# Expert results written to their token's place, and the attention mask applied by GpSimd

## The diff under test

The mask matmuls of ps_ks are gone; GpSimd instead clears the probabilities outside the band after the exponential, by four affine selects a round. `probs` has four slots in place of two, and the product with V, the inverse of its sums and the normalising come one round later. The rows of rows_in grow by two columns, the expert that the token ranked first (coded) and twice the token's number. From these VectorE works out for each row of a tile the place `2 * token + which`; GpSimd writes each tile's rows there by four indirect DMAs, in place of ScalarE's one plain store. A row that holds no token goes to a place of its own behind the others. The combine reads rows_out by one plain 512 KB load a chunk, issued by SyncE. rows_in is preset by one copy from DRAM (`blank`) in place of 20 stores of zeros.

```diff
@@ -346,7 +345,8 @@
                     dve.wait_ge(pe_out, i)
-                    nc.vector.tensor_copy(m.XB[:, bass.ds((i - 2) * CH, CH)], ps_ht[p][:]).then_inc(dve_h, 1)
+                    nc.vector.tensor_copy(m.xs[:, bass.ds((i - 2) * KT, KT), 0:D],
+                                          ps_ht[p][:].rearrange("p (k f) -> p k f", k=KT)).then_inc(dve_h, 1)
                 if last and mode == LAST:
...
@@ -504,14 +504,14 @@
         q_st, k_st = sb("q_st", [P, 2, 4, S], F32R), sb("k_st", [P, 2, 4, S], F32R)
-        probs = sb("probs", [P, 2, 2, 2 * KEYS])
+        probs = sb("probs", [P, 4, 2, 2 * KEYS])
         mx, mx_high = sb("mx", [P, 2, 4, 2]), sb("mx_high", [P, 2, 4, 2], F32R)
...
             "dve_mx", "dve_mh", "dve_m", "dve_q2", "dve_high", "dve_hl", "dve_on", "dve_x"))
-        act_st, act_p, act_ln, act_inv, act_op, pool_v, cleared = (sem(k) for k in (
-            "act_st", "act_p", "act_ln", "act_inv", "act_op", "pool_v", "cleared"))
+        act_st, act_p, act_ln, act_inv, act_op, pool_v, pool_p, pool_go, cleared = (sem(k) for k in (
+            "act_st", "act_p", "act_ln", "act_inv", "act_op", "pool_v", "pool_p", "pool_go", "cleared"))
         block = ctx.enter_context(nc.Block())
...
@@ -537,19 +537,19 @@
         def _(pe):
-            pe.sem_inc(pe_pv, 1)
+            pe.sem_inc(pe_pv, 3)
...
-            def score(ps, left, right, p, r, jj, t):
+            def score(ps, left, right, p, r, jj, t, start):
...
                 return nc.tensor.matmul(ps[:, jj, t * KEYS:(t + 1) * KEYS], left[rows, p, r // 2, t * P:(t + 1) * P],
-                                        right[rows, p, r // 2, t * WINDOW:t * WINDOW + KEYS], start=False, stop=(t == 1),
+                                        right[rows, p, r // 2, t * WINDOW:t * WINDOW + KEYS], start=start, stop=(t == 1),
                                         skip_group_check=True)
...
@@ -559,7 +559,6 @@
                     pe.wait_ge(act_p, R * (i - 1) + r)
-                    masked(ps_ks)
                 if q and r % 2 == 0:
...
@@ -567,10 +566,10 @@
                         for jj in range(2):
-                            mm_q = score(ps_qs, q_st, k_st, p, r, jj, t)
+                            mm_q = score(ps_qs, q_st, k_st, p, r, jj, t, False)
                     if k:
                         for jj in range(2):
-                            mm_k = score(ps_ks, k_st, q_st, 1 - p, other(r), jj, t)
+                            mm_k = score(ps_ks, k_st, q_st, 1 - p, other(r), jj, t, t == 0)
                 if q:
...
@@ -578,7 +577,7 @@
-                pe.wait_ge(act_p, R * i + r + 1)
+                pe.wait_ge(pool_p, R * i + r + 1)
                 if r == 0:
...
@@ -587,7 +586,7 @@
                     for jj in range(2):
-                        pr = probs[:, r % 2, jj, t * KEYS:(t + 1) * KEYS]
+                        pr = probs[:, r % 4, jj, t * KEYS:(t + 1) * KEYS]
                         v, s = v_rows.start + 32 * jj, sum_rows.start + 32 * jj
...
@@ -618,10 +617,10 @@
                         scores_round(i, p, r, q, k)
-                    if r and k:
-                        pv_round(i - 1, 1 - p, r - 1)
-                    if r == 0 and o:
-                        pv_round(i - 2, p, R - 1)
+                    if r >= 2 and k:
+                        pv_round(i - 1, 1 - p, r - 2)
+                    if r < 2 and o:
+                        pv_round(i - 2, p, R - 2 + r)
                     if r == 1 and q and k:
...
@@ -658,12 +657,8 @@
         def _(sp):
-            step = P * ZEROS // D
-            for first in range(0, ROWS, step):
-                rows = m.rows_in[first:min(first + step, ROWS), :]
-                n = (min(first + step, ROWS) - first) * D // P
-                sp.dma_start(rows.rearrange("(p k) f -> p (k f)", p=P), m.zeros[:, 0:n]).then_inc(cleared, 16)
-            sp.wait_ge(cleared, -(-ROWS // step) * 16)
+            sp.dma_start(m.rows_in[:, :], m.dram["blank"]).then_inc(cleared, 16)
+            sp.wait_ge(cleared, 16)
...
@@ -679,7 +674,7 @@
                 v_rows, sum_rows = places(r)
-                act.wait_ge(pe_pv, n + 2)
+                act.wait_ge(pe_pv, n + 4)
                 nc.scalar.activation(den_ln[v_rows, :], ps_pv[sum_rows, r % 2, 0:S], ACT.Ln).then_inc(act_ln, 1)
...
@@ -689,11 +684,11 @@
                         act.wait_ge(pe_pv, R * (i - 1) + r)
-                        nc.scalar.activation(probs[:, r % 2, :, :], ps_ks[:, :, 0:2 * KEYS], ACT.Exp).then_inc(act_p, 1)
-                    if r and k:
-                        inverse(i - 1, r - 1)
-                    if r == 0 and o:
-                        inverse(i - 2, R - 1)
+                        nc.scalar.activation(probs[:, r % 4, :, :], ps_ks[:, :, 0:2 * KEYS], ACT.Exp).then_inc(act_p, 1)
+                    if r >= 2 and k:
+                        inverse(i - 1, r - 2)
+                    if r < 2 and o:
+                        inverse(i - 2, R - 2 + r)
                     if r == 4 and o:
...
@@ -716,12 +711,32 @@
+            def keep(slot, cols, pattern, base, sign):
+
+                n = cols.stop - cols.start
+                return nc.gpsimd.affine_select(probs[:, slot, :, cols], probs[:, slot, :, cols], [[0, 2], [pattern, n]],
+                                               ALU.is_ge, 0.0, base=base, channel_multiplier=sign)
+
+            def near(i, r):
+
+                pool.wait_ge(act_p, R * i + r + 1)
+                pool.sem_inc(pool_go, 1)
+                keep(r % 4, slice(0, WINDOW), 1, WINDOW, -1)
+                keep(r % 4, slice(WINDOW, KEYS), -1, 0, 1)
+                keep(r % 4, slice(KEYS, KEYS + P), 1, 0, -1)
+                keep(r % 4, slice(KEYS + P, 2 * KEYS), -1, 0, 1).then_inc(pool_p, 1)
+
+            def turn(i, p, q=True, k=True, o=True, s=True):
+                for r in range(R):
+                    if k:
+                        near(i - 1, r)
+                    if r == 3 and q and o:
+                        pool.wait_ge(pe_pv, R * (i - 1) + 3)
+                        v_copy(i, p)
+
             v_copy(0, 0)
             v_copy(1, 1)
-            with pool.Fori(2, B - 1, 2) as b:
-                for k in range(2):
-                    pool.wait_ge(pe_pv, R * (b + k) - R + 1)
-                    v_copy(b + k, k)
+            turns(pool, turn)
...
@@ -770,10 +785,10 @@
                         maximum(i, r)
-                    if k and r:
-                        normalise(i - 1, 1 - p, r - 1)
-                    if r == 0 and o:
-                        normalise(i - 2, p, R - 1)
+                    if k and r >= 2:
+                        normalise(i - 1, 1 - p, r - 2)
+                    if r < 2 and o:
+                        normalise(i - 2, p, R - 2 + r)
                     if r == 2 and s:
...
@@ -862,6 +877,7 @@
             pick(logits, first)
+            nc.vector.tensor_scalar(m.xs[:, :, D], inv[:], -1.0, float(E), ALU.mult, ALU.add)
             nc.vector.tensor_tensor(work[:], logits[:], over(red), ALU.subtract).then_inc(exp_in, 1)
...
@@ -899,8 +915,9 @@
                                          ends[:].unsqueeze(1).broadcast_to([P, NTILES, E]), ALU.is_ge))
-            then(nc.vector.tensor_reduce(of_tile[:], passed[:, :, 0:E - 1], AX.X, ALU.add))
-            then(nc.vector.tensor_copy(m.tile_expert[:], of_tile[:]))
+            then(nc.vector.tensor_reduce(m.tile_number[:], passed[:, :, 0:E - 1], AX.X, ALU.add))
+            nc.vector.tensor_copy(m.xs[:, :, D + 1], token)
+            then(nc.vector.tensor_copy(m.tile_expert[:], m.tile_number[:]))
...
@@ -912,21 +929,23 @@
         m.share, m.place = sb("share", [P, 2, NT]), sb("place", [P, 2, NT], mybir.dt.uint32)
-        m.tile_expert = sb("tile_expert", [P, NTILES], mybir.dt.int32)
+        m.tile_expert, m.tile_number = sb("tile_expert", [P, NTILES], mybir.dt.int32), sb("tile_number", [P, NTILES])
+        m.xs = sb("xs", [P, NT, ROW])
         with ExitStack() as before:
...
         w = sb("w", [P, 3, 2 * HID + 3 * D])
-        x_rows, x_t, y_rows = sb("x_rows", [P, 3, SLOTS]), sb("x_t", [P, 2, SLOTS]), sb("y_rows", [P, 2, SLOTS])
+        x_rows, x_t, y_rows = sb("x_rows", [P, 3, KT, ROW]), sb("x_t", [P, 2, SLOTS]), sb("y_rows", [P, 2, SLOTS])
         act_s, hid = sb("act_s", [P, 2, SLOTS]), sb("hid", [P, 2, 3, SLOTS])
-        back, mixed = sb("back", [P, 2, 2, CH]), sb("mixed", [P, 2, 2, CH])
+        back, mixed = sb("back", [P, 2, KT, 2, P]), sb("mixed", [P, 2, 2, CH])
+        target = sb("target", [P, 2, KT], mybir.dt.uint32)
         psum = lambda name: [ctx.enter_context(nc.psum_tensor(f"ex_{name}{k}", [P, CH], F32)) for k in range(2)]
...
         loaded, stored = ([sem(f"{k}{r}") for r in range(n)] for k, n in (("loaded", 3), ("stored", 2)))
-        gathered = [sem(f"gathered{r}") for r in range(2)]
-        scattered, pe_x, act_x, pe_1, pe_3, act_1, dve_h, pe_y, dve_y = (sem(k) for k in (
```

(84 more changed lines are left out.)

## The computation

```python
# layer 0, attention: 16 heads of 8 features, a band of 64 on either side
band = jnp.abs(idx[:, None] - idx[None, :]) <= WINDOW // 2
mask = jnp.where(band, 0.0, -jnp.inf)
scores = jnp.einsum('bhqd,bhkd->bhqk', q, k) * SCALE + mask
attn = jax.nn.softmax(scores, axis=-1)
out = jnp.einsum('bhqk,bhkd->bhqd', attn, v)
# layer 0, experts
scores = jax.nn.softmax(xt @ Wg.T, axis=-1)
w, idx = jax.lax.top_k(scores, 2)
w = w / (w.sum(axis=-1, keepdims=True) + 1e-20)
cw = jnp.zeros((T, E)).at[jnp.arange(T)[:, None], idx].add(w)
h = silu(einsum('td,ehd->teh', xt, W1)) * einsum('td,ehd->teh', xt, W3)
y = einsum('te,ted->td', cw, einsum('teh,edh->ted', h, W2))
```

## Where the time went without the edit

| | |
|---|---|
| Time, median of 3 runs | 3471.65 us (3469.97 to 3475.31) |
| Time of the profiled execution | 3466.27 us |
| Its span in the profile | 3464.1 us |
| TensorE busy | 2834.2 us, 82% |
| ScalarE busy | 2098.0 us, 61% |
| VectorE busy | 2033.5 us, 59% |
| GpSimd busy | 1251.8 us, 36% |
| Mean granted TensorE clock | 0.899 of full |

### Profiler output for the unedited kernel

The page is one execution under the profiler, slowest core; times in us unless marked ns, Lnnn a source line. Parts: engine busy times, 40 slices in busy tenths (PEclk is TensorE's granted clock), DMA queues, the critical chain, the costliest instruction groups (busy, mean ns, idle before and its releaser), DMA issues. The chain is left out here.

```text
span 3464.1 us, 53587 instructions
## 1 busy us (share of the span) xinstructions
PE 2834.2 (82%) x15920; PEld 1595.7 (46%) x15920; DVE 2033.5 (59%) x7279; ACT 2098.0 (61%) x3467; POOL 1251.8 (36%) x1684
## 2 busy tenths in 40 slices
PE   5799999999720499951279999999999999999954
PEld 4455555555610255530235555555555555555522
DVE  5566666666530133322467777777777777777744
ACT  2377677677100122210178888888888888888832
POOL 1000000000247200037545555555555555555521
PEclk9799999999555799975589999999999999999975
DMA  3300000000011233321000000000000000000000
GB/s 117 131 1 0 0 0 0 0 0 1 0 42 52 98 116 126 123 69 53 23 19 1 10 1 3 8 3 8 3 8 1 10 1 3 8 1 1 1 13 36
DMA packets 39331, 94.32 MB, mean 27 GB/s; under 512 B 7898, under 2 KB 9840, under 8 KB 38896
## 3 DMA queue, kind: packets, MB, share of 16 engines
q1 hardware_dynamic: 25344, 65.24, 5.5%
q0 software_dynamic: 8192, 16.79, 1.6%
q10 hardware_dynamic: 5616, 10.23, 0.8%
HBM read 59.19 MB, written 33.03 MB: 27 GB/s over the span
## 5 line engine op out<-in xcount | busy, mean ns | idle before, releaser
L1231 PE MATMUL blk_bank<-h,wb 128*128 128x512 f32 x1024 | 523.3, 593 | 0.0
L1224 PE MATMUL blk_bank<-x,wb 128*128 128x512 f32 x1024 | 523.0, 593 | 0.0
L86 DVE TENSOR_SCALAR z<-blk_bank,blk_mv,blk_rstd 128x128 f32<-128x128 f32 x1024 | 349.6, 404 | 111.4 <-POOL blk_rstd L1385 109.2
L1312 ACT ACTIVATE h<-blk_bank,wb 128x512 f32<-128x512 f32 x512 | 336.6, 686 | 98.1 <-PE blk_bank L1224 98.1
L692 ACT ACTIVATE probs<-ps_ks 128x768 f32<-128x768 f32 x256 | 207.8, 812 | 198.8 <-PE ps_ks L551 198.1
L743 DVE TENSOR_REDUCE mx<-ps_qs 128x4 f32<-128x768 f32 x256 | 244.7, 956 | 103.7 <-PE ps_qs L551 93.7
L1048 DVE TENSOR_TENSOR ex_hid<-ex_ps,ex_act_s 128x512 f32<-128x512 f32 (+1 forms) x117 | 80.7, 690 | 342.1 <-PE ex_ps L981 342.1
L1224 PEld LDWEIGHTS blk_bank<-x,wb 128*128 128x128 f32 x1024 | 184.9, 191 | 184.2 <-issue 183.5
L717 POOL COPY v_aug<-v_all 128x256 f32 (+1 forms) x32 | 12.8, 403 | 709.8 <-PE ps_pv L594 698.1
L1231 PEld LDWEIGHTS blk_bank<-h,wb 128*128 128x128 f32 x1024 | 184.7, 191 | 182.1 <-issue 180.8
L965 POOL DMA_INDIRECT ex_back<-rows_out,ex_place x128 | 120.9, 945 | 403.4 <-DMA rows_out<-ex_y_rows 362.9
(11 more groups left out here) (216 smaller groups left out, 7169.2 us busy)
## 6 DMA issues: line engine op xcount, KB each, us to landing
ex_w<-in_w_exp SPq DMA_DIRECT2D x39, 544.0 KB, 3.7
ex_x_rows<-rows_in SPq DMA_DIRECT2D x39, 256.0 KB, 3.9
rows_out<-ex_y_rows ACTq DMA_DIRECT2D x39, 256.0 KB, 2.0
rows_in<-zeros SPq DMA_DIRECT2D x19, 512.0 KB, 5.1
wb<-in_wb SPq DMA_DIRECT2D x8, 581.0 KB, 3.8
x_in<-in_x SPq DMA_DIRECT2D x16, 256.0 KB, 2.8
X<-in_x SPq DMA_DIRECT2D x16, 256.0 KB, 2.9
out<-n_out SPq DMA_DIRECT2D x16, 256.0 KB, 2.0
```

The costliest lines, as they stand in the source:

```text
L86: ins = nc.vector.tensor_scalar(z[:, s], ps[:, s], ln.mv[:, k, 0:1], ln.rstd[:, k:k + 1], ALU.subtract, ALU.mult)
L1224: nc.tensor.matmul(ps_h[j][:], weights_b(n)[:, D + j * P:D + (j + 1) * P], x1[:, n % 3, :], start=True, stop=True).then_inc(pe_h[j], 1)
L1231: mm = nc.tensor.matmul(ps_f[:], weights_b(n)[:, D + FF + j * P:D + FF + (j + 1) * P], h[:, n % 2, j, :], start=(j == 0), stop=(j == 3))
L1312: nc.scalar.activation(h[:, n % 2, j, :], ps_h[j][:], ACT.Gelu_apprx_tanh, bias=bias_b(n, 3 + j)).then_inc(act_h[j], 1)
```

## Timing with the edit

Run time went down by 4.9%.

The changed kernel took 3302.18 us (median of 4 runs, 3300.85 to 3304.07), beside 3470.81 us for the kernel before on the same chip: a ratio of 0.951, 95% interval 0.950 to 0.953. The profiled execution has a span of 3299.1 us, against 3464.1 us.

The account below looks back on a forecast made before the run. The prediction held attention bound by TensorE and the combine by GpSimd's indirect reads. It took 70 us off for attention and 100 for the experts: 3471.65 - 70 - 100 = 3302 us, range 3262 to 3350 us.

Parts of the forecast that it names:

- the load: Combine: plain 512 KB loads landing in 5.1 us, two buffers, give 3.6 us a chunk against VectorE's 2.8 us.
- The tail of the last tile: End of the experts' tiles: only the last tile's four indirect writes show, adding about 5 us.
- Their matrix time: Attention: the two mask matmuls' matrix time after overlap with neighbours, some 85 us of about 125 us modelled busy time.
- the estimate of 1.2 to 1.9: Attention: four GpSimd selects take 1.2 us a round at the copy's rate, 1.9 us at the dearest row's; hidden.
- the allowance for the engines beside TensorE: Attention: exp (812 ns) and the maximum still gate each round, so 70 us counted from some 85 us.
- the 85: Attention: some 85 us of matrix time for the two mask matmuls, after overlap with neighbours.
- 100 us for the experts: Experts: combine about 64 us instead of 169, saving 105 us, or 100 after the last tile's tail.
- The other side: Attention: selects at three times the dearest rate, GpSimd 5.7 us a round, kernel near 4110 us; chance of slower 0.05.
- the dearest rate: Attention: dearest GpSimd row in the profile, 1270 ns for 512 elements, putting four selects at 1.9 us a round.

## Review

### Why the prediction was right

**The combine was the main cause: 167.5 us became 52.4 us, and the kernel with the experts' part alone was 113.4 us faster, of 168.6 us in all.** The prediction read from the profile that GpSimd's 128 indirect reads filled the stage while VectorE had 44.6 us of work, and expected plain loads to bring it down to 64 us. That direction and the place were right. The term that was mis-sized is the load: it took 5.1 us for 512 KB, from the row of a store to DRAM, and concluded that two buffers would bind at 3.6 us a chunk of 512 tokens. Such a load landed in 3.8 us, so VectorE binds, at 2.9 us a chunk, and the stage is 12 us shorter than forecast. The page before had a nearer row, a load from DRAM of 544 KB that landed in 3.7 us:

```profile
ex_w<-in_w_exp SPq DMA_DIRECT2D x39, 544.0 KB, 3.7
```

With it in the same sum, half of 3.7 + 2 us, a chunk takes 2.85 us, beside VectorE's 2.8.

**The tail of the last tile was sized right.** The prediction put about 5 us on the last four indirect writes, which nothing hides; from the last tile's copy to the combine's first read it is 7.5 us in place of 3.0, so 4.5 us. The writes of the other tiles are hidden, as it said: from the end of attention to the last tile's copy the traces differ by 0.4 us. The longer rows that go through the experts (520 bytes in place of 512) and the extra VectorE operation cost nothing that can be seen.

**Attention gave 53 us where 70 were counted.** The mechanism was right: with the two mask matmuls put back and everything else of the change left in, the kernel took 3352.92 us in place of 3302.18, and 50 of attention's 53 us were gone. Their matrix time was right too: three rounds of eight gave back 0.32 to 0.33 us each, which is 84 us if all had. So was the claim that four selects on GpSimd would stay hidden: they take 1.45 us a round, within the estimate of 1.2 to 1.9, and TensorE's products waited for them for 1.0 us in the whole kernel. What was too small is the allowance for the engines beside TensorE: the prediction took 15 us off the 85, and it was 31. Four rounds of eight are as long with the mask matmuls put back as without them. The exponentials that end three of these four have no wait before them, so ScalarE's own instructions fill these rounds: 2.46 us twice and 2.76 us. Two of the three were 2.32 us in the kernel before; with the mask matmuls put back they are 2.47 us, so they grew by the rest of the change.

**Which engine took the 31 us is only in part shown.** I first held ScalarE alone to blame. With its inverse of the softmax sums cut to 8 of 256 columns, the changed kernel lost 33.9 us, but the kernel before lost 32.7 us under the same cut, and attention's gain stayed 53 us. With the copies of the query and key stacks cut as well, before and after the change, the gain was 62.8 us: taking ScalarE's work away brings back about 10 of the 31 us. For the other 21 us the trace of the changed kernel with these cuts shows TensorE waiting 0.69 us a turn (a turn is one of the 32 sequences) for the parts that VectorE splits off for the next sequence; in the kernel before with the cuts it does not wait there. In the changed kernel itself, beside the one with the mask matmuls put back, TensorE's waits grew by 0.77 us a turn, 0.49 for VectorE's results and 0.28 for ScalarE's copies. How the 31 us divide there is not settled: these rows name only what came last, and no run took work off VectorE.

**The sum.** 70 us off for attention and 100 us for the experts gave 3302 us; the traces give 53 and 111. Two errors, 17 us too much and 11 us too little, cancel for the most part; attention's first exponential came 1.1 us earlier, and the timed medians lie 168.6 us apart where the spans of the two profiled executions lie 165.0 apart. The agreement within 1 us is luck. The other side, selects at three times the dearest rate, did not come: a select of 256 elements took 408 ns.

### What to carry to other kernels

When a stage is one engine issuing small indirect transfers, move them to where that engine is idle and read back in order: four indirect writes a tile cost nothing that shows beside the 8.8 us from one tile to the next, while 128 indirect reads at the same 1.25 us each made a stage of 167.5 us. After such a move, size the new stage by the next engine's busy time in that window (44 us here). When matmuls are taken from an engine that is 92% busy, count their matrix time round by round, not over the whole stage: here the rounds that ScalarE's own instructions filled gave nothing back. A cut that speeds up the kernel after must also be tried on the kernel before, since it may speed up both alike, as the cut of ScalarE's inverse did (33.9 and 32.7 us).

### What was unexpected of the hardware

VectorE's cast of 128x256 from SBUF is slower where GpSimd's selects run beside it. The casts into part_high (VectorE's split of the next sequence) had a median of 274 and 277 ns in the kernel before. Here they are with ScalarE's inverse and copies cut to 8 columns, first in the kernel before, then in the changed kernel:

```profile
L733 DVE CAST part_high<-XB x32: 273/275/285, 121.7 to 781.4; 128x256 fp32r x28, 128x256 fp32r<-128x256 f32 x4
L733 DVE CAST part_high<-k_all x32: 276/278/288, 121.9 to 781.6; 128x256 fp32r x28, 128x256 fp32r<-128x256 f32 x4
...
L748 DVE CAST part_high<-XB x32: 284/396/397, 122.0 to 723.3; 128x256 fp32r x28, 128x256 fp32r<-128x256 f32 x4
L748 DVE CAST part_high<-k_all x32: 286/373/374, 122.2 to 723.6; 128x256 fp32r x28, 128x256 fp32r<-128x256 f32 x4
```

In the latter the casts of one turn run from 567.33 to 568.02 us and a round's selects from 566.57 to 567.87. In the changed kernel without the cut, where the selects end at 552.23 us and the casts start at 552.15, the medians are 294 and 286 ns. With the cut the two casts together are 0.22 us longer than in the kernel before, and they stand in the chain for which TensorE waited 0.69 us a turn there; so up to 0.22 us of that wait may come from the selects themselves. The Trainium skill, in "SBUF — State Buffer", section "Who interferes with whom", says that VectorE's copies and casts can enter a mode that takes the port pair shared with GpSimd, and that the one that comes second then waits for the whole instruction. The casts' growth agrees with such a clash; its size, about 0.1 us each, is less than a whole select of 318 to 408 ns, which a cast that comes late in a select would explain. No run took the selects away to show it alone.

A single copy of 10140 KB from DRAM to DRAM, issued at 118.2 us ahead of the first exponential, landed in 34.5 us, some 300 GB/s; the first exponential came at 148.7 us, 1.1 us earlier than before.
